# Part of the down projections as one full-precision matmul, in a recurrence-plus-experts layer on eight cores

## The chip, the cores and the metric

The kernel runs on all eight cores of one Trainium2 chip, each with an eighth of the tokens (512 of 4096) and all weights. The metric is the device time of the slowest core in microseconds, as the median of several runs. TensorE (PE in the profile) multiplies, VectorE (DVE), ScalarE (ACT) and GpSimd (POOL) work element by element, and SyncE (SP) issues the transfers.

## The reference

Every token vector has D = 128 features. After a layer norm, two branches are added to the input:

```python
xn = layernorm(x)
# branch 1: a diagonal complex recurrence over each sequence of 256
h[t] = lambda * h[t-1] + B_norm @ xn[t]
out1 = (C @ h).real + xn * D_skip
# branch 2: 64 routed experts of width 88 and a shared one of width 176
rw = route(xn)          # top 4 of 8 groups, top 8 experts, weights * 2.5
y = sum over e of (silu(xn @ Wg[e].T) * (xn @ Wu[e].T)) @ Wd[e].T * rw[:, e]
y += (silu(xn @ Sg.T) * (xn @ Su.T)) @ Sd.T
out = x + out1 + y
```

All experts are computed densely and weighted by `rw`, which is zero for those not chosen. Everything is float32.

## The kernel before, in words

**Units.** The hidden width of all experts together is cut into 46 *units*: units 0 and 1 are the shared expert (88 rows each), and units 2 to 45 each take two rows of each of the 64 experts, 128 rows. Four units form a *group* (11 groups, `i`), whose weights arrive in one transfer as three *blocks* of 128x512: block `3i` is gate, `3i+1` up, `3i+2` down. `raw_w` holds four groups as loaded, `w_parts` four groups as high and low parts.

**High and low parts.** A product of float32 numbers is made of three matmuls on a reduced-precision type (float32r): high weights by high data, low weights by high data, high weights by low data (`three_passes`, L892 to L894). The high part is a cast on ScalarE (`block_hi` L512 for weights, `hi` L546 for a unit's hidden values), the low part a subtraction, on GpSimd (`block_lo` L414, `lo` L441) or on VectorE (`block_lo` L789, `unit_lo` L794). Only the router's logits (L962) are plain float32 matmuls; a profile shows each as two MATMUL records.

**A unit.** TensorE writes gate and up to PSUM (`gate_and_up`); ScalarE makes silu of the gate (L535); VectorE multiplies up by the routing weights (`up`, L687) and by the silu (`product`, L703); ScalarE takes the high part; GpSimd or VectorE the low part; TensorE adds the down projection into `p_y` (`down`). `DOWN_TRAIL` and `HI_TRAIL` say how many units behind gate and up a unit's down and high part stand in the queues. Each engine runs its list in order, and semaphores join them. Gate banks: three, from unit 16 four; up banks: three. A bank is freed by the product (or low part) that read it.

**The head.** Warm-up matmuls on zeros run while the input loads; then norm, transposes (L885), x's high and low parts, unit 0 in halves, the logits. VectorE computes the routing, some 8 us. Until its weights have been turned (`weight_turn`, behind unit 7's gate), ScalarE copies silu and up of the first units (those below EARLY) to SBUF, where VectorE finds them later.

**The rest.** The recurrence's steps (angles, rotations, scans) stand in hand-written slots, numbered by unit, of ScalarE, VectorE and GpSimd (`recurrence`, `between`). `drive` and `join` are its matmuls. SLOT_OF says at which unit a weight block is split. SyncE loads group `i` when the low parts of group `i-4` exist. The last two units' downs and the join are made in halves of 256 columns, so that the first half can be stored early.

## Time and profile before

| what | value |
|---|---|
| median of 3 runs (128.08 to 128.66) | 128.4 us |
| the profiled execution | 127.65 us |
| span of its slowest core, core 0 | 125.9 us |
| spans of the eight cores | 122.3 to 125.9 us |
| busy on core 0: TensorE | 113.5 us, 90% |
| VectorE | 112.9 us, 90% |
| GpSimd | 93.2 us, 74% |
| ScalarE | 81.8 us, 65% |

The span goes from a core's first to its last instruction; the device time has some more around it. A busy share is an average over stages. "PEclk" in a row is the clock granted to TensorE as a share of 2.4 GHz; it has two levels, 1 and 0.5.

### The profile page before, as it was taken

To read this page: it belongs to the slowest core of one execution; us is meant where nothing else is said; L and a number is where in the kernel's file an instruction comes from. 1 tells how busy PE (TensorE), PEld (TensorE's weight loads), DVE (VectorE), ACT (ScalarE), POOL (GpSimd) and SP (SyncE) were. 2 spreads that over 40 slices of the span, in tenths; PEclk is the share of its full clock that TensorE was granted. 3 is DMA by queue.
4 is the path that set the end of the run, shared out by engine and by line. 5 is a ranking of instruction groups with operands and counts; after the bars stand their busy time and mean duration, and the time that the engine had idled before them with its cause. 6 is when DMAs were issued, how large, how long until landed. Compare 5 with 4: busy or idle time off the path is not lost.

```text
span 125.9 us, 1652 instructions; the slowest of 8 cores (122.3 to 125.9 us)
## 1 busy us (share of the span) xinstructions
PE 113.5 (90%) x468; PEld 88.0 (70%) x468; DVE 112.9 (90%) x196; ACT 81.8 (65%) x155; POOL 93.2 (74%) x87
## 2 busy tenths in 40 slices
PE   6749999999379999979999999759999999999991
PEld 2239688886147788756778887447688878888891
DVE  0752999799999999999989999999999999999972
ACT  4035999973668689657997876336578586466510
POOL 3424889999579888449569999858739999881650
PEclk9975699999955899999999999967999999999999
DMA  3999960003400606107002936000000000000002
GB/s 88 143 280 310 315 225 0 0 5 49 201 0 0 247 6 199 51 0 250 5 3 31 387 100 234 0 0 0 0 0 5 0 3 0 0 0 0 0 5 83
DMA packets 2844, 10.15 MB, mean 81 GB/s; under 512 B 315, under 2 KB 1043, under 8 KB 2835
## 3 DMA queue, kind: packets, MB, share of 16 engines
q1 hardware_dynamic: 2835, 10.04, 26.0%
q8 instruction: 4, 0.07, 0.2%
q14 instruction: 5, 0.04, 0.1%
HBM read 9.78 MB, written 0.26 MB: 80 GB/s over the span
## 4 chain that ended last, share of the span: by engine, by line
PE 57%; DVE 20%; issue 9%; ACT 6%; DMA 4%; POOL 1%; SPq 1%; DVEq 0%
PE p_y L892 6%; PE p_y L893 6%; PE p_y L894 6%; PE p_g L892 6%; PE p_u L892 5%; PE p_u L894 5%; PE p_u L893 5%; PE p_g L894 5%; PE p_g L893 5%; DVE hid L703 4%; DMA small_in<-small 4%; DVE up_w L687 2%; PE p_s L892 2%; DVE p_g L703 2%; PE p_s L894 2%
## 5 line engine op out<-in xcount | busy, mean ns | idle before, releaser
L441 POOL TENSOR_TENSOR hid_lo<-hid,hid_hi 128x512 fp32r<-128x512 f32 (+1 forms) x25 | 34.7, 1400 | 17.4 <-ACT hid_hi L546 17.3
L414 POOL TENSOR_TENSOR w_lo<-raw_w,w_hi 128x512 fp32r<-128x512 f32 x26 | 36.4, 1412 | 3.3 <-ACT w_hi L512 3.3
L535 ACT ACTIVATE p_g<-p_g 128x512 f32<-128x512 f32 x30 | 17.5, 583 | 15.1 <-PE p_g L894 15.0
L687 DVE TENSOR_TENSOR up_w<-p_u,weight_T 128x512 f32<-128x512 f32 x37 | 25.1, 680 | 0.1
L512 ACT CAST w_hi<-raw_w 128x512 fp32r<-128x512 f32 x33 | 20.6, 625 | 1.5 <-DMA raw_w<-routed 1.5
L546 ACT CAST hid_hi<-hid 128x512 fp32r<-128x512 f32 (+1 forms) x26 | 15.7, 616 | 8.8 <-DVE hid L703 8.6
L892 PE MATMUL p_y<-hid_hi,w_hi 128*128 128x512 f32 x42 | 17.2, 410 | 2.1 <-POOL hid_lo L441 2.1
L892 PE MATMUL p_g<-x_hi,w_hi 128*128 128x512 f32 x37 | 15.7, 424 | 3.4 <-DVE hid_lo L794 2.5
L892 PE MATMUL p_u<-x_hi,w_hi 128*128 128x512 f32 x44 | 17.7, 403 | 0.0
L894 PE MATMUL p_u<-x_lo,w_hi 128*128 128x512 f32 x44 | 17.6, 401 | 0.0
L893 PE MATMUL p_u<-x_hi,w_lo 128*128 128x512 f32 x44 | 17.6, 400 | 0.0
L894 PE MATMUL p_y<-hid_lo,w_hi 128*128 128x512 f32 x42 | 16.8, 401 | 0.0
L893 PE MATMUL p_y<-hid_hi,w_lo 128*128 128x512 f32 x42 | 16.8, 400 | 0.0
L893 PE MATMUL p_g<-x_hi,w_lo 128*128 128x512 f32 x37 | 14.9, 404 | 0.0
L894 PE MATMUL p_g<-x_lo,w_hi 128*128 128x512 f32 x37 | 14.9, 404 | 0.0
L703 DVE TENSOR_TENSOR p_g<-p_g,up_w 128x512 f32<-128x512 f32 x20 | 13.9, 694 | 0.5
L794 DVE TENSOR_TENSOR hid_lo<-p_g,hid_hi 128x512 fp32r<-128x512 f32 x20 | 13.6, 680 | 0.4 <-ACT hid_hi L546 0.3
L892 PEld LDWEIGHTS p_g<-x_hi,w_hi 128*128 128x128 f32 x37 | 7.2, 193 | 7.5 <-issue 4.0
L546 ACT CAST hid_hi<-p_g 128x512 fp32r<-128x512 f32 x20 | 11.8, 591 | 0.5 <-DVE p_g L703 0.5
L892 PEld LDWEIGHTS p_y<-hid_hi,w_hi 128*128 128x128 f32 x42 | 8.3, 198 | 5.0 <-POOL hid_lo L441 3.0
L894 PEld LDWEIGHTS p_u<-x_lo,w_hi 128*128 128x128 f32 x44 | 8.5, 194 | 1.9
L892 PEld LDWEIGHTS p_u<-x_hi,w_hi 128*128 128x128 f32 x44 | 8.5, 194 | 1.9
(187 smaller groups left out, 215.5 us busy)
## 6 DMA issues: line engine op xcount, KB each, us to landing
raw_w<-routed SPq DMA_DIRECT2D x10, 768.0 KB, 4.6
raw_w<-routed SPq DMA_DIRECT2D x1, 512.0 KB, 7.4
x_in<-x_tok SPq DMA_DIRECT2D x2, 128.0 KB, 2.9
raw_w<-routed SPq DMA_DIRECT2D x1, 256.0 KB, 9.3
raw_lru<-lru_mats SPq DMA_DIRECT2D x1, 256.0 KB, 10.2
x_res<-x_feat SPq DMA_DIRECT2D x1, 256.0 KB, 12.6
y_feat<-early_up SPq DMA_DIRECT2D x2, 128.0 KB, 1.7
small_in<-small SPq DMA_DIRECT2D x1, 242.0 KB, 5.4
```

What stands on the lines that cost most here:

```text
L414: pool.tensor_tensor(block_part(b, 1), raw_block(b), block_part(b, 0).bitcast(F32), ALU.subtract).then_inc(w_lo_pool, 1)
L441: pool.tensor_tensor(hid_parts[1][0:rows(u), u % RING, :], hid[0:rows(u), u % RING, :], hid_parts[0][0:rows(u), u % RING, :].bitcast(F32), ...
L512: act.copy(block_part(b, 0), raw_block(b)).then_inc(w_hi_ready, 1)
L535: act.activation(early_silus[u][0:rows(u), :] if u < EARLY else gate, gate, ACT.Silu).then_inc(silu_ready, 1)
L546: act.copy(hid_parts[0][0:rows(u), u % RING, :], hid_place(u)).then_inc(hi_ready, 1)
L687: dve.tensor_tensor(up_w[:, u % UP_RING, :], banks[UP_BANK[u]][:, :], weight_T[:, :], ALU.mult).then_inc(up_ready, 1)
L703: dve.tensor_tensor(hid_place(u), gate, other, ALU.mult).then_inc(hid_ready, 1)
L794: dve.tensor_tensor(hid_parts[1][:, u % RING, :], hid_place(u), hid_parts[0][:, u % RING, :].bitcast(F32), ALU.subtract).then_inc(lo_dve, 1)
L892: pe.matmul(out_, w_hi, m_hi, start=start, stop=False)
L893: pe.matmul(out_, w_lo, m_hi, start=False, stop=False)
L894: return pe.matmul(out_, w_hi, m_lo, start=False, stop=stop)
```

## The change

22 of the 46 units get their down projection as one plain float32 matmul straight from `raw_w` (or `raw_sdown`) and from the hidden values: units 0 and 1 and those of groups 0, 1, 5, 8 and 10 (`FULL`). Their high and low parts, and those of their down weights, are no longer made. All low parts of weights are made on GpSimd; those of units are split between GpSimd and VectorE (even units from 16 on). GpSimd also multiplies silu by up for units 0 to 4 (`pre_product`), before the routing weights exist, and VectorE then applies the weights in one instruction to units 2 to 4 (`weighted`). EARLY falls from 9 to 8. Downs start two units earlier. In the head there are three more warm-up matmuls before the transposes' input and three behind them, and unit 0's low-weight matmuls follow the logits. Two angle steps move to ScalarE and GpSimd. SyncE's load of a group waits for the last down of a full group four before it. The last product is made in halves. The helpers `wait_hid`, `wait_up`, `wait_hi` and `wait_place_free` count the semaphores by the new lists.

```diff
@@ -70,13 +70,15 @@
...
     UP_RING = 3
-    EARLY = RING + 3
-    WARM_UP = 10
+    EARLY = 8
+    PRE = 5
+    WARM_UP = 13
     LISTED = 8 + NG - TOP_GROUPS
-    HI_TRAIL = ((5, 6), (10, 5), (11, 4), (13, 3), (U, 2))
-    DOWN_TRAIL = ((9, 10), (11, 9), (12, 6), (40, 5), (U, 4))
+    HI_TRAIL = ((16, 3), (U, 2))
+    DOWN_TRAIL = ((7, 7), (9, 6), (11, 5), (15, 4), (40, 5), (U, 4))
+    FULL_GROUPS = (0, 1, 5, 8, GROUPS - 1)
     W_RING = 4
@@ -263,17 +268,17 @@
-        HEAD_BLOCKS = [0, 1, 3, 4, 6, 7, 2]
-        SLOT_OF = {5: 9, 9: 10, 10: 11, 8: 12, 12: 13, 13: 14, 11: 15, 14: 19} | {
-            b: (b // KINDS - 1) * GU + b % KINDS for b in range(5 * KINDS, BLOCKS)}
+        FULL = [u for u in range(U) if u < SC or (u - SC) // GU in FULL_GROUPS]
+        SPLIT = [u for u in range(U) if u not in FULL]
+        HEAD_BLOCKS = [0, 1, 3, 4, 6, 7]
+        SLOT_OF = {9: 7, 10: 8, 8: 9, 11: 10, 12: 12, 13: 13, 14: 15} | {
+            b: (b // KINDS - 1) * GU + b % KINDS + (b // KINDS == GROUPS - 2)
+            for b in range(5 * KINDS, BLOCKS) if b % KINDS < 2 or b // KINDS not in FULL_GROUPS}
         LATER_BLOCKS = sorted(SLOT_OF, key=SLOT_OF.get)
         BLOCK_ORDER = HEAD_BLOCKS + LATER_BLOCKS
-        FIRST_DVE_LO = FOUR_GATES
-        POOL_BLOCKS = HEAD_BLOCKS + [b for b in LATER_BLOCKS if SLOT_OF[b] >= FIRST_DVE_LO]
-        DVE_BLOCKS = [b for b in LATER_BLOCKS if b not in POOL_BLOCKS]
-        DVE_LO = [u for u in range(FIRST_DVE_LO, U - 4) if u % 4 != 3]
-        POOL_LO = [u for u in range(U - 1) if u not in DVE_LO]
+        DVE_LO = [u for u in SPLIT if u >= FOUR_GATES and u % 2 == 0]
+        POOL_LO = [u for u in SPLIT if u not in DVE_LO]
         def slot_blocks(u):
@@ -282,16 +287,34 @@
...
         def wait_block_lo(eng, b):
-            if b in POOL_BLOCKS:
-                eng.wait_ge(w_lo_pool, POOL_BLOCKS.index(b) + 1)
-            else:
-                eng.wait_ge(w_lo_dve, DVE_BLOCKS.index(b) + 1)
+            eng.wait_ge(w_lo_ready, BLOCK_ORDER.index(b) + 1)
+        def wait_hi(eng, u):
+            eng.wait_ge(hi_ready, SPLIT.index(u) + 1)
         def wait_lo(eng, u):
...
                 eng.wait_ge(lo_ready, POOL_LO.index(u) + 1)
+        def wait_hid(eng, u):
+            if u < SC:
+                eng.wait_ge(pre_ready, u + 1)
+            else:
+                eng.wait_ge(hid_ready, u - SC + 1)
+        def wait_up(eng, u):
+            eng.wait_ge(up_ready, u - PRE + 1)
+        def wait_place_free(eng, u):
+            v = u - RING
+            if v in FULL:
+                eng.wait_ge(y_done, v + 1)
+            else:
+                wait_lo(eng, v)
         def wait_bank_free(eng, u, bank):
@@ -351,8 +381,12 @@
...
-                    for kind in range(KINDS):
+                    for kind in range(2):
                         wait_block_lo(sp, (i - RAW_RING) * KINDS + kind)
+                    if i - RAW_RING in FULL_GROUPS:
+                        sp.wait_ge(y_done, last_unit(i - RAW_RING) + 1)
+                    else:
+                        wait_block_lo(sp, (i - RAW_RING) * KINDS + 2)
                 sp.dma_start(raw_w[:, i % RAW_RING, :, :],
@@ -423,24 +457,34 @@
...
                                ALU.subtract).then_inc(shared_lo_ready, 1)
-            for b in HEAD_BLOCKS[:-1]:
+            def pre_product(u):
+                pool.wait_ge(silu_ready, u + 1)
+                pool.wait_ge(early_ready, u + 1)
+                place = early_silus[u][0:rows(u), :]
+                pool.tensor_tensor(place, place, early_ups[u][0:rows(u), :], ALU.mult).then_inc(pre_ready, 1)
+            for b in HEAD_BLOCKS[:4]:
                 block_lo(b)
...
                     rates()
-                if b == 7:
-                    powers()
-                    pool.wait_ge(sdown_hi_ready, 1)
-                    pool.tensor_tensor(sdown[1][:, :, :], raw_sdown[:, :, :], sdown[0][:, :, :].bitcast(F32),
-                                       ALU.subtract).then_inc(sdown_lo_ready, 1)
-            def last_head_block():
-                block_lo(HEAD_BLOCKS[-1])
+            for u in range(PRE):
+                pre_product(u)
+            powers()
+            for b in HEAD_BLOCKS[4:]:
+                block_lo(b)
+            lru_lo()
             def lo(u):
-                pool.wait_ge(hi_ready, u + 1)
-                pool.tensor_tensor(hid_parts[1][0:rows(u), u % RING, :], hid[0:rows(u), u % RING, :],
-                                   hid_parts[0][0:rows(u), u % RING, :].bitcast(F32),
-                                   ALU.subtract).then_inc(lo_ready, 1)
+                wait_hi(pool, u)
+                pool.tensor_tensor(hid_parts[1][:, u % RING, :], hid[:, u % RING, :],
+                                   hid_parts[0][:, u % RING, :].bitcast(F32), ALU.subtract).then_inc(lo_ready, 1)
+            def clamp():
+                after(pool, angle_step, ANGLE, "less_b")
+                pool.tensor_scalar(angles[:, 2, :], angles[:, 2, :], 3.1415925, -3.1415925, ALU.min,
+                                   ALU.max).then_inc(angle_step, 1)
@@ -489,15 +533,14 @@
             def state_lo_im():
...
-            between = {0: lru_lo, 1: last_head_block, 9: gamma, 18: re_cos, 19: im_sin, 21: im_cos, 22: re_sin,
-                          29: out_re_cos, 31: out_im_sin, 33: out_re_sin, 35: out_im_cos, 37: state_lo_re,
-                          40: state_lo_im}
-            for u in range(U - 1):
+            between = {9: gamma, 15: clamp, 18: re_cos, 20: im_sin, 22: im_cos, 23: re_sin,
+                       29: out_re_cos, 31: out_im_sin, 33: out_re_sin, 35: out_im_cos, 37: state_lo_re,
+                       40: state_lo_im}
+            for u in range(EARLY - 1, U - GU):
                 if u in POOL_LO:
...
                 for b in slot_blocks(u):
-                    if b in POOL_BLOCKS:
-                        block_lo(b)
+                    block_lo(b)
                 if u in between:
@@ -595,36 +642,30 @@
             def state_hi_im():
...
-            recurrence = {11: angle, 12: turns, 23: decay_table, 17: sine, 18: cosine, 19: drive_tables, 38: state_hi_re, 41: state_hi_im}
-            DRIVE_OUT_SLOTS = [11, 13]
...
+            recurrence = {9: weight_out, 11: angle, 13: turns, 14: whole_turns, 23: decay_table, 18: sine, 19: cosine,
+                          20: drive_tables, 38: state_hi_re, 41: state_hi_im}
+            DRIVE_OUT_SLOTS = [12, 14]
             def lru_hi():
...
-            head = {0: [3], 1: [4], 2: [6], 3: [7], 6: [2]}
-            head_parts = {4: sdown_hi, 5: lru_hi}
+            head = {0: [3], 1: [4], 4: [6], 5: [7]}
             for u in range(U):
...
                 for v in trailing(u, HI_TRAIL):
-                    hi(v)
-                    if v == RING - 1:
-                        weight_out()
+                    if v in SPLIT:
+                        hi(v)
                 if u in DRIVE_OUT_SLOTS:
...
                     block_hi(b)
-                if u in head_parts:
-                    head_parts[u]()
+                if u == 6:
+                    lru_hi()
                 if u in recurrence:
                     recurrence[u]()
-            for u in range(U - 2, U):
-                hi(u)
...
         def _(dve):
@@ -687,21 +728,30 @@
...
+            def weighted(u):
+                dve.wait_ge(weight_turned, 1)
+                dve.wait_ge(pre_ready, u + 1)
+                dve.scalar_tensor_tensor(hid_place(u), early_silus[u], ROUTED_SCALE, p_s[:, :],
+                                         ALU.mult, ALU.mult).then_inc(hid_ready, 1)
             def product(u):
-                gate = early_silus[u][0:rows(u), :] if u < EARLY else banks[GATE_BANK[u]][:, :]
...
+                gate = early_silus[u] if u < EARLY else banks[GATE_BANK[u]][:, :]
+                wait_up(dve, u)
                 dve.wait_ge(silu_ready, u + 1)
-                if u >= RING:
-                    wait_lo(dve, u - RING)
-                dve.tensor_tensor(hid_place(u), gate, other, ALU.mult).then_inc(hid_ready, 1)
+                if u >= EARLY and u not in DVE_LO:
+                    wait_place_free(dve, u)
+                dve.tensor_tensor(hid_place(u), gate, up_w[:, u % UP_RING, :], ALU.mult).then_inc(hid_ready, 1)
+            def last_product():
+                u = U - 1
+                wait_up(dve, u)
+                dve.wait_ge(silu_ready, u + 1)
+                wait_place_free(dve, u)
+                for h in range(2):
+                    dve.tensor_tensor(hid_place(u)[:, half(h)], banks[GATE_BANK[u]][:, half(h)],
+                                      up_w[:, u % UP_RING, half(h)], ALU.mult).then_inc(last_hid, 1)
             def step(ins):
@@ -831,33 +866,23 @@
...
-            recurrence = {13: [(turned, "whole_turns")], 14: [(turned, "less_a")],
-                          15: [(turned, "less_b")], 16: [(turned, "clamped")],
-                          23: [(rotated, "in_re")], 26: [(rotated, "in_im")],
+            recurrence = {15: [(turned, "less_a")], 16: [(turned, "less_b")],
+                          24: [(rotated, "in_re")], 26: [(rotated, "in_im")],
                           27: [(scan, 0, 0), (scan, 0, 1)], 28: [(scan, 1, 0)], 29: [(scan, 1, 1)],
                           35: [(rotated, "h_re")], 39: [(rotated, "h_im")], 41: [(carry,)]}
-            for u in range(SC, U):
-                if u == SC:
-                    up(u)
-                if u < EARLY - 1:
-                    up(u + 1)
-                elif u >= EARLY:
-                    up(u)
+            for u in range(SC, PRE):
+                weighted(u)
+            for u in range(PRE, U):
+                up(u)
                 for f, *k in recurrence.get(u, []):
                     f(*k)
-                product(u)
+                if u < U - 1:
+                    product(u)
                 if u - 1 in DVE_LO:
                     unit_lo(u - 1)
-                for b in slot_blocks(u):
-                    if b in DVE_BLOCKS:
-                        block_lo(b)
...
+            last_product()
             dve.wait_ge(carried_ready, 1)
@@ -871,8 +896,11 @@
         def _(pe):
             pe.wait_ge(zeros_ready, 1)
-            for _ in range(WARM_UP - 2):
-                pe.matmul(p_y[:, :], zeros[:, 0:P], zeros[:, :], start=True, stop=True)
+            def warm(count):
+                for _ in range(count):
+                    pe.matmul(p_y[:, :], zeros[:, 0:P], zeros[:, :], start=True, stop=True)
+            warm(WARM_UP - 2)
@@ -885,6 +913,7 @@
...
                     last.then_inc(x_turned, 1)
+            warm(3)
             def three_passes(out_, hi_lo, moving, start, stop):
@@ -916,30 +945,40 @@
...
             def down(u):
-                if u == 0:
-                    pe.wait_ge(sdown_lo_ready, 1)
-                if u >= SC and (u - SC) % GU == 0:
+                first, last = u == 0, u == U - 3
+                if u in FULL:
+                    if u == 0:
+                        pe.wait_ge(sdown_loaded, 16)
+                    if u == SC:
+                        pe.wait_ge(first_down_loaded, 16)
+                    if u >= SC + GU and (u - SC) % GU == 0:
+                        pe.wait_ge(raw_loaded[(u - SC) // GU], 16)
+                    wait_hid(pe, u)
+                    pe.matmul(p_y[:, :], full_down(u), hid_place(u), start=first, stop=last).then_inc(y_done, 1)
+                    return
+                if (u - SC) % GU == 0:
                     wait_block_lo(pe, (u - SC) // GU * KINDS + 2)
                 wait_lo(pe, u)
-                moving = [h[0:rows(u), u % RING, :] for h in hid_parts]
-                three_passes(p_y[:, :], unit_weights(u, 2), moving, u == 0, u == U - 3).then_inc(y_done, 1)
+                moving = [h[:, u % RING, :] for h in hid_parts]
+                three_passes(p_y[:, :], unit_weights(u, 2), moving, first, last).then_inc(y_done, 1)
             def last_downs():
-                wait_lo(pe, U - 2)
+                wait_hid(pe, U - 2)
                 for h in range(2):
...
+                    pe.matmul(p_last[h][:, 0:HALF_T], full_down(U - 2), hid_place(U - 2)[:, half(h)], start=False,
+                              stop=False)
+                for h in range(2):
+                    pe.wait_ge(last_hid, h + 1)
+                    pe.matmul(p_last[h][:, 0:HALF_T], full_down(U - 1), hid_place(U - 1)[:, half(h)], start=False,
+                              stop=True).then_inc(half_done, 1)
             def drive(k):
...
                     pe.wait_ge(weight_T_ready, 1)
+                    wait_hid(pe, EARLY - 1)
                 else:
@@ -948,39 +987,41 @@
...
                 pe.wait_ge(drive_moved, 2)
-                pe.wait_ge(hid_ready, U - 2)
+                wait_hid(pe, U - 3)
                 for k in range(2):
...
-            def logits():
-                pe.wait_ge(small_loaded, 16)
-                for s in range(SUB):
-                    if s % (SUB // 2) == 0:
-                        pe.wait_ge(x_T_ready, s // (SUB // 2) + 1)
+            def logits(h):
+                pe.wait_ge(x_T_ready, h + 1)
+                for s in range(SUB)[subs(h)]:
                     last = pe.matmul(p_s[:, s * E:(s + 1) * E], x_T[:, s * P:(s + 1) * P], gate_T[:, :],
                                      start=True, stop=True)
-                last.then_inc(logits_ready, 1)
+                if h == 1:
+                    last.then_inc(logits_ready, 1)
             def first_gate_and_up():
                 pe.wait_ge(shared_hi_ready, 1)
-                pe.wait_ge(shared_lo_ready, 1)
                 for h in range(2):
...
                     for kind in range(2):
-                        for w in unit_weights(0, kind):
-                            pe.matmul(first_banks[kind][:, half(h)], w, x_hi[:, half(h)], start=False, stop=False)
-                    if h == 0:
-                        logits()
+                        pe.matmul(first_banks[kind][:, half(h)], unit_weights(0, kind)[0], x_hi[:, half(h)],
+                                  start=False, stop=False)
+                pe.wait_ge(small_loaded, 16)
+                for h in range(2):
+                    logits(h)
+                pe.wait_ge(shared_lo_ready, 1)
+                for kind in range(2):
+                    pe.matmul(first_banks[kind], unit_weights(0, kind)[1], x_hi[:, :], start=False, stop=False)
                 pe.wait_ge(x_lo_ready, 2)
...
-            DRIVE_BEHIND = [4, 8]
+            DRIVE_BEHIND = [7, 9]
```

## Rows read from the trace of the kernel before

**Rows 1.** Spans and granted clocks of two cores.
```profile
core 0: 125.9 us, clock 0.932
core 1: 122.3 us, clock 1.000
```
**Rows 2.** Timeline of TensorE, core 0: start, duration, line, out<-in, count, [idle before].
```profile
8.64 0.49 PE L974 MATMUL p_g<-x_hi,shared_hi 128*88 128x256 f32 x1 [1.57 <-POOL shared_lo L424]
...
15.10 0.40 PE L892 MATMUL p_g<-x_hi,w_hi 128*128 128x512 f32 x1
...
17.86 0.39 PE L892 MATMUL p_g<-x_hi,w_hi 128*128 128x512 f32 x1
18.08 0.39 PE L893 MATMUL p_g<-x_hi,w_lo 128*128 128x512 f32 x1
...
123.00 0.28 PE L894 MATMUL p_g<-hid_lo,w_hi 128*128 128x256 f32 x1
```
**Rows 3.** Timeline of TensorE, core 1.
```profile
11.03 0.39 PE L892 MATMUL p_g<-x_hi,w_hi 128*128 128x512 f32 x1
...
119.45 0.28 PE L894 MATMUL p_g<-hid_lo,w_hi 128*128 128x256 f32 x1
```
**Rows 4.** Stretches of core 0: length, busy of each engine, PEclk, DMA share, GB/s.
```profile
26.50:44.00 17.50, 14.80 (x50) 10.59 (x49) 17.40 (x19) 10.99 (x22) 15.05 (x12) 0.80 0.27 90
44.00:90.00 46.00, 42.60 (x176) 33.15 (x175) 45.30 (x63) 32.38 (x62) 36.72 (x29) 0.96 0.25 87
```
**Rows 5.** Waits, core 0: who waited for whom, total us, times, longest.
```profile
POOL hid_lo L441 <- ACT hid_hi L546: 17.3, 14, 3.1
...
PE p_g L892 <- DVE hid_lo L794: 2.5, 2, 2.3
```
**Rows 6.** VectorE's groups by shape (busy us, mean ns); last, L703 over 20.2 to 37.4.
```profile
L703 DVE TENSOR_TENSOR p_g<-p_g,up_w 128x512 f32<-128x512 f32 x20 | 13.9, 694 | 0.5
L794 DVE TENSOR_TENSOR hid_lo<-p_g,hid_hi 128x512 fp32r<-128x512 f32 x20 | 13.6, 680 | 0.4 <-ACT hid_hi L546 0.3
L703 DVE TENSOR_TENSOR hid<-hid,up_w 128x512 f32<-128x512 f32 x4 | 7.5, 1871 | 0.0
L789 DVE TENSOR_TENSOR w_lo<-raw_w,w_hi 128x512 fp32r<-128x512 f32 x7 | 7.3, 1048 | 0.0
...
20.20:37.40 17.20, 12.72 (x9) 0.93 0.15 47
```
**Rows 7.** ScalarE's high parts of units, by shape.
```profile
L546 ACT CAST hid_hi<-hid 128x512 fp32r<-128x512 f32 x24 | 14.5, 615 | 8.6 <-DVE hid L703 8.6
```
**Rows 8.** GpSimd's groups on core 0, then one row of core 1's timeline.
```profile
L414 POOL TENSOR_TENSOR w_lo<-raw_w,w_hi 128x512 fp32r<-128x512 f32 x26 | 36.4, 1412 | 3.3 <-ACT w_hi L512 3.3
L441 POOL TENSOR_TENSOR hid_lo<-hid,hid_hi 128x512 fp32r<-128x512 f32 x23 | 32.1, 1409 | 17.4 <-ACT hid_hi L546 17.3
...
14.23 1.30 POOL L414 TENSOR_TENSOR w_lo<-raw_w,w_hi 128x512 fp32r<-128x512 f32 x1 [0.19 <-ACT w_hi L512]
```
**Rows 9.** The logits' matmuls: core 0 twice by narrow windows and whole, then core 1.
```profile
9.57 0.31 PE L962 MATMUL p_s<-small_in,x_T 128*128 128x64 f32 x1
9.67 0.63 PE L962 MATMUL p_s<-small_in,x_T 128*128 128x64 f32 x2
...
9.57 1.80 PE L962 MATMUL p_s<-small_in,x_T 128*128 128x64 f32 x8
11.13 0.49 PE L974 MATMUL p_g<-x_hi,shared_hi 128*88 128x256 f32 x1
...
7.57 1.27 PE L962 MATMUL p_s<-small_in,x_T 128*128 128x64 f32 x8
8.65 0.33 PE L974 MATMUL p_g<-x_hi,shared_hi 128*88 128x256 f32 x1
```
**Rows 10.** DMA issues: operation, count, KB each, median us to landing.
```profile
raw_w<-routed SPq DMA_DIRECT2D x10, 768.0 KB, 4.6
```
**Rows 11.** The stretch of 8 to 15 us of core 0.
```profile
8.00:15.00 7.00, 6.36 (x24) 5.33 (x25) 4.17 (x17) 4.26 (x8) 4.28 (x7) 0.53 1.00 304
```

92 lines of the change are left out of this document (35 added, 57 removed).

## The prediction

> **What bounds the kernel now.** I read the spans first: the cores end at different times [rows 1]. The page has TensorE and VectorE both 90% busy, GpSimd 74%, ScalarE 65%. Two engines at 90% call for stages, so next the timeline of TensorE and the stretches. I call *stream* what TensorE runs from unit 2's gate to the last down projection. On core 0 it starts at 15.10 and its last matmul at 123.00 [rows 2]; on core 1 at 11.03 and 119.45 [rows 3]: 107.9 and 108.4 us. So the slowest core is the one whose stream starts last, and a time is start + stream (108.0 with its last matmul) + a tail of 2.8 (123.1 to 125.9).
>
> What fills the stream? Reduced-precision matmuls of 512 columns start 0.227 us apart at the full clock (17.86 and 18.08, repeated over the whole timeline [rows 2]). By the code, 44 units of gate and up are 264 of them, 44 downs 132, two drives 6: 402 x 0.2275 = 91.5; the join and the last two downs are 24 halves at 0.12, 2.9; the four weight transposes 0.36. That is 94.7, so 13.3 us of the stream are waits and slow clock. They lie between 26.5 and 90: there VectorE is busy 17.4 of 17.5 and 45.3 of 46 us, while TensorE has holes [rows 4]. TensorE's longest wait names VectorE's low part; GpSimd waited 17.3 us for high parts, which wait for VectorE's products in their turn [rows 5]. VectorE bounds the stream, with TensorE right behind it: a unit costs TensorE nine matmuls, 2.05 us, and VectorE an up, a product and a low part, also 2.05.
>
> **What the other engines lose.** VectorE's product with a PSUM operand takes 0.69, a low part 0.68. With both inputs in SBUF, weight low parts average 1.05 and four early products 1.87; the nine early products together took 12.7 [rows 6]. Products 0 to 4 leave VectorE, 5 to 7 stay of the costly kind (1.2 each), 8 becomes a common one: 12.7 - 3.6 - 0.7 = 8.4 less. Three `weighted` replace three ups one for one. Unit low parts fall from 21 to 9: 8.2. All seven weight low parts go: 7.3. With two angle steps, 1.8, that is some 26 of 113 us. ScalarE drops 22 high parts of units and six weight casts at 0.6 [rows 7]: 17 us. GpSimd's big instructions were 25 unit low parts, 26 weight blocks and the shared one; they become 15, 28 and five products: 52 down to 48, 1.41 each [rows 8]. So VectorE stops being the bound, and what TensorE itself must do decides.
>
> **What TensorE gains in work.** A full-precision down replaces three passes, 0.68. Only the logits' four calls are such matmuls in this trace: eight records, 64 columns each. On core 0 at half clock the eight take 1.56 (9.57 to 11.13), on core 1 at full clock 1.08 [rows 9]: 0.39 and 0.27 a call. Halving the clock adds 0.12, so at full clock only 0.12 of a call scales with it; taken wholly as streaming that is 1.9 ns a column, 0.96 for 512, with the fixed 0.15 **1.1 us**. The lower bound is two records at the reduced rate, **0.45**. One spacing decides between them: the first record starts at 9.57, the second at 9.67, so 64 columns pass in at most 0.10 at half clock, 0.8 ns a column at full; 512 columns then take 0.41 to 0.43 a record, and I take **0.86 a call**. The extreme bound, everything proportional to columns, is 0.27 x 8 = 2.16. The stream after: gate and up 60.1; 24 three-pass downs 16.4; 20 full ones 17.2; four half calls of the last two units 1.7; drives 1.4, join 1.4, transposes 0.4: **98.6**, 3.9 more than before.
> Here a rule speaks against the change. The Trainium skill ("FP8 and Floating Point Precision", TensorE Precision Notes) says that true FP32 makes four passes through the array. Four at this trace's spacing are an estimated 0.91 a call, and 22 calls would be 1.1 us more than my sum; no 512-column call of that kind is in this trace.
>
> **What waits remain** (T is the stream's start, gaps from core 1's rows). TensorE runs units 2 to 7 and the transposes to T+8.5, downs 0 and 1, unit 8, down 2, unit 9, downs 3 and 4 to T+15.6, unit 10 and down 5 to T+17.8. GpSimd finishes block 4 at T+4.5 (14.23 + 1.30 on core 1 [rows 8]); five products of 1.27 end at T+10.9, `powers` takes 1.2, blocks 6 and 7 end at T+14.7, and unit 10 wants them at T+15.6: no wait. VectorE has `weighted`(4) at T+11.6, three ups and products 4.1, ScalarE's `weight_out` 0.6, up and product(8) 1.4: T+17.7, and unit 11 takes product(8)'s bank at T+17.8. No slack; 0.5 for collisions.
> Behind that, `lo(10)` stands in GpSimd's queue ahead of later weight blocks, and its high part comes three units later (HI_TRAIL). GpSimd idles, then has lo(10), block 11, lo(11), lo(12), block 12, lo(13), block 13 at 1.4: unit 18's up (T+35.2) wants block 13 at about T+36.4, 1.2 us; unit 22's up wants block 16, 0.7. `re_sin`, now in slot 23, holds up VectorE's `in_im` in slot 26 for some 2.5; VectorE's slack leaves 0.3 of it to TensorE. Together 2.7 us of waits in place of 13.3.
> Costed at nothing: product(u) now waits for down(u-6), which TensorE issues ahead of unit u. On SyncE's queue group 4's load waits for down(5) (T+18) and group 5's for down(9) (T+26), with every later load queued behind; a load takes 4.6 [rows 10] and ScalarE wants them in slots 12 and 16, T+23.5 and T+33. The cover for group 4 is 1 us; without it ScalarE's silus, then unit 15's bank, are late by the rest. The two half products of the end (1.5 with up(45)) lie under 4.8 us of downs and join, so the tail keeps its 2.8.
>
> **The head.** Core 0's stream is late because its granted clock was 0.53 over 8 to 15, half speed (1.2 GHz) for most of it [rows 11], after TensorE had idled 1.57 us for `shared_lo` [rows 2]; core 1 started 4.1 earlier. The three matmuls behind the transposes, and `shared_lo` wanted only behind the logits, fill that gap; three more ahead of the transposes lie where TensorE waits for its input anyway. If core 0 then keeps 2.4 GHz: high halves at 7.8, logits to 9.4, unit 0 at 10.3, unit 1 at 11.7; block 1's low part comes at 12.8 (weights land at 9.5, two casts, two low parts). Start about 12.3. If it does not, 14.5. On a core like 1 the three matmuls cost 0.4. I take 12.3 for the slowest core.
>
> **Sum.** 12.3 + 98.6 + 2.7 + 2.8 = 116.4 against 125.9. The profiled execution took 127.65, 1.75 above its span, and the median of the runs is 0.75 above that: 128.4 - 9.5, **118.9**. Likeliest case: 117 to 121.
>
> **Rivals.**
> 1. *GpSimd becomes the bound* (15%). All weight low parts and five products share one queue in strict order. For: units 10 to 22 already cost 1.9, and each further low part that GpSimd is behind passes on at units 18, 22, 26 and 30. Against: 17.3 us of its waits were for high parts. Price with four more at 1.4: 124.5.
> 2. *VectorE and GpSimd block each other ahead of unit 11* (10%). Products 5 to 7 read SBUF twice while GpSimd does blocks 6, 7 and `lru_lo`. At the excess of the 1.87 row, 1.2, three cost 3.5 with no slack there: 122.4. The Trainium skill ("SBUF — State Buffer", SBUF: two separate sides) says of such a pair that whichever starts first holds the shared ports for its whole instruction and the other blocks; 1.87 against 0.69 agrees.
> 3. *The clock* (10%). The head stays at half clock (+2.2), and some 7 us at half clock, as core 0 has between 26.5 and 44 (0.80 of 17.5 [rows 4]), now fall on a stream without waits that hide them (+3.5): 124.6.
> 4. *Slower than before* (5%): the full-precision call. The gains without it are 13.3 - 2.7 + 2.8 = 13.4, over 22 calls 0.61; from 0.68 + 0.61 = 1.29 us a call the change loses. At 1.1 the result is 124; at 2.16 it is 118.9 + 22 x 1.3 = 147.5.
> 5. *The call is cheaper* (3%): 0.45 takes off 9, the other engines stopping it near 113.
>
> The forecast has 57%. The range, 116 to 124.5, holds it and most of rivals 1 to 3, leaving out about 2 in 10. Half a per cent, 0.6 us and the spread of the runs shown, is about what a measurement tells from nothing. Faster 0.94, same 0.01, slower 0.05.
>
> **What would show it.** Right: two records of 128x512 a full call, starting 0.43 apart; a stream of 101 to 102 us with under 4 us idle; VectorE 85 to 90 us busy; GpSimd the releaser at units 18 and 22 for about 1 us each; the latest stream start near 12.3. Wrong: records 0.55 or more apart; TensorE waiting over 4 us for weight low parts at units 18 to 30; a start at 14 or later; a half-clock stretch inside the stream.

## The result, and the profile after

The changed kernel is slower. Its median is 132.37 us (four runs, 131.59 to 132.85) against 128.53 us of the kernel before in the same session (four runs, 128.08 to 128.69): a ratio of 1.029, with a 95% interval of 1.022 to 1.036. Forecast was 118.9 us. The profiled execution took 132.62 us; its slowest core is core 0, with a span of 130.8 us (127.7 to 130.8 over the eight). In a few executions, whatever the kernel (one of 132.33 us of the kernel before, one of 132.16 us in x8), the four cores of one die show a lower granted clock and end some per cent later; nothing is read from them, and the ratios leave them out.

First the page: the busy times of the slowest core, and below them TensorE, VectorE and the granted clock in 40 slices of 3.3 us.

```profile
PE 115.4 (88%) x448; PEld 82.5 (63%) x448; DVE 97.6 (75%) x171; ACT 67.4 (52%) x127; POOL 84.8 (65%) x84
...
PE   6999980099999999987989999949999989999991
...
DVE  0759999969429445797368996999989958899722
...
PEclk9999998555599999999999999999999999999999
```

VectorE did lose its load, as forecast (112.9 to 97.6 us). But TensorE is empty for two slices, from about 20 to 26 us, and the clock is at half from the second of them to the third slice behind them. No such hole was in the kernel before. The stretches of core 0, cut at its edges, show it (the columns are those of [rows 4]).

```profile
11.42:18.90 7.48, 7.48 (x34) 5.93 (x32) 7.03 (x39) 7.47 (x17) 7.33 (x10) 1.00 0.77 269
18.90:26.04 7.14, 0.36 (x2) 0.00 (x0) 7.09 (x1) 2.66 (x6) 7.14 (x7) 0.72 0.00 0
26.04:44.00 17.96, 17.96 (x48) 11.14 (x48) 11.88 (x17) 5.91 (x11) 5.86 (x7) 0.73 0.09 22
44.00:90.00 46.00, 42.38 (x173) 31.87 (x172) 34.20 (x47) 29.10 (x57) 36.16 (x28) 1.00 0.22 78
```

In 18.90 to 26.04 TensorE does next to nothing, VectorE is busy 7.09 us with *one* instruction, and GpSimd is busy without a break. In the stretch behind it TensorE never pauses, but its clock is 0.73 of full: 9.7 of the 17.96 us at half. What did VectorE do for 7 us? Its timeline on core 0:

```profile
17.66 8.32 DVE L831 TENSOR_TENSOR weight<-chosen_eps,sums 128x512 f32<-128x512 f32 x1
```

TensorE's, where the transposes of `weight` begin:

```profile
26.04 1.12 PE L933 MATMUL p_s<-ident,weight 128*128 128x128 f32 x4 [6.78 <-DVE weight L831]
```

GpSimd's:

```profile
16.06 6.24 POOL L465 TENSOR_TENSOR hid<-hid,early_up 88x512 f32<-88x512 f32 x5
22.26 0.73 POOL L434 TENSOR_TENSOR cols<-cols 128x2 f32<-128x2 f32 x1
22.95 2.48 POOL L448 TENSOR_TENSOR w_lo<-raw_w,w_hi 128x512 fp32r<-128x512 f32 x2
25.39 1.73 POOL L453 TENSOR_TENSOR lru_w_lo<-raw_lru,lru_w_hi 128x512 fp32r<-128x512 f32 x1
```

And the row of VectorE in the kernel before, core 0:

```profile
19.61 0.69 DVE L781 TENSOR_TENSOR weight<-chosen_eps,sums 128x512 f32<-128x512 f32 x1
```

The same instruction, the routing weights spread over the expert rows, took 0.69 us before and takes 8.32 now (8.29 to 8.34 on all eight cores). It reads two operands in SBUF. It began while GpSimd was in its second early product and ended 0.55 us after the low part of block 7: seven GpSimd instructions went by first. TensorE's transposes need it, so TensorE stood still for 6.78 us. I call this standing of VectorE the *block*; a block with a number is one of weights.

In the kernel before, on core 0, GpSimd paused 0.18 to 0.20 us ahead of each of blocks 3, 4, 6 and 7, waiting for ScalarE's high parts; its timeline at blocks 6 and 7:

```profile
18.24 1.30 POOL L414 TENSOR_TENSOR w_lo<-raw_w,w_hi 128x512 fp32r<-128x512 f32 x1 [0.19 <-ACT w_hi L512]
19.73 1.72 POOL L414 TENSOR_TENSOR w_lo<-raw_w,w_hi 128x512 fp32r<-128x512 f32 x1 [0.19 <-ACT w_hi L512]
```

`weight` began at 19.61, in such a pause, and it was GpSimd's low part of block 7 that waited for VectorE (1.72 against 1.30). On the other seven cores `weight` met such a pause too (0.69 to 0.84 us). The five products of the changed kernel have their operands ready and leave no pause.

TensorE's three largest waits in the changed kernel, core 0 (columns as in [rows 5]):

```profile
PE p_s L933 <- DVE weight L831: 6.8, 1, 6.8
PE p_g L921 <- DVE hid_lo L836: 2.6, 3, 2.0
PE p_u L921 <- POOL w_lo L448: 2.0, 2, 1.3
```

The full-precision down projection, in the chain of work that ended last (start, duration, line, records):

```profile
48.76 0.86 PE p_y L957 x2
```

Unit 2's gate and the last matmul of core 0, in the timeline of TensorE (against [rows 2]):

```profile
11.42 0.39 PE L921 MATMUL p_g<-x_hi,w_hi 128*128 128x512 f32 x1
...
127.47 0.59 PE L973 MATMUL p_g<-hid,raw_w 128*128 128x256 f32 x2
```

So the stream began 3.7 us earlier than before and lasted 116 us where 108 was and 101.3 (98.6 + 2.7) was forecast. That stretch as a whole:

```profile
11.42:127.47 116.05, 104.73 (x406) 76.77 (x405) 90.65 (x146) 62.37 (x120) 79.29 (x67) 0.94 0.19 65
```

GpSimd's two large groups on the page (against [rows 8]), and the transfers (against [rows 10]):

```profile
L448 POOL TENSOR_TENSOR w_lo<-raw_w,w_hi 128x512 fp32r<-128x512 f32 x28 | 37.6, 1357 | 10.1 <-ACT w_hi L555 10.1
...
L480 POOL TENSOR_TENSOR hid_lo<-hid,hid_hi 128x512 fp32r<-128x512 f32 x15 | 19.6, 1312 | 20.6 <-ACT hid_hi L589 20.6
...
raw_w<-routed SPq DMA_DIRECT2D x10, 768.0 KB, 6.8
```

GpSimd has idle time to spare (30.7 us of waits for ScalarE in these two groups). The loads take 6.8 us to landing where 4.6 was, yet only 1.2 us of ScalarE's time waits for them.

### The profile page after: what moved, and what is told of

It reads as the page before. It is cut to its first block, busy times and chain, and to the rows that moved or that the text cites. A ratio compares the mean times of both kernels' runs of the same rounds, so it can differ in the third digit from the quotient of the medians.

```text
span 130.8 us, 1522 instructions; the slowest of 8 cores (127.7 to 130.8 us)
## 1 busy us (share of the span) xinstructions
PE 115.4 (88%) x448; PEld 82.5 (63%) x448; DVE 97.6 (75%) x171; ACT 67.4 (52%) x127; POOL 84.8 (65%) x84
## 4 chain that ended last, share of the span: by engine, by line
PE 42%; POOL 18%; DVE 17%; issue 9%; DMA 5%; ACT 4%; SPq 1%; DVEq 0%; POOLq 0%; ACTq 0%
PE p_y L957 12%; POOL w_lo L448 8%; POOL hid_lo L480 7%; DVE weight L831 6%; DMA raw_w<-routed 5%; PE p_u L921 4%; POOL lru L494 4%; PE p_u L923 4%; PE p_u L922 4%; PE p_g L921 3%; PE p_g L923 3%; PE p_g L922 3%; DVE route L774 2%; PE p_y L923 2%; PE p_y L921 2%
## 5 line engine op out<-in xcount | busy, mean ns | idle before, releaser
L480 POOL TENSOR_TENSOR hid_lo<-hid,hid_hi 128x512 fp32r<-128x512 f32 x15 | 19.6, 1312 | 20.6 <-ACT hid_hi L589 20.6
L921 PE MATMUL p_g<-x_hi,w_hi 128*128 128x512 f32 x37 | 19.7, 531 | 2.6 <-DVE hid_lo L836 2.6
L957 PE MATMUL p_y<-hid,raw_w 128*128 128x512 f32 x32 | 16.8, 617 | 0.0
L745 DVE TENSOR_TENSOR hid<-p_g,up_w 128x512 f32<-128x512 f32 x21 | 14.5, 688 | 0.6
L922 PE MATMUL p_g<-x_hi,w_lo 128*128 128x512 f32 x37 | 14.7, 398 | 0.0
L923 PE MATMUL p_g<-x_lo,w_hi 128*128 128x512 f32 x37 | 14.7, 398 | 0.0
L589 ACT CAST hid_hi<-hid 128x512 fp32r<-128x512 f32 x15 | 9.0, 609 | 2.3 <-DVE hid L745 2.3
L922 PEld LDWEIGHTS p_u<-x_hi,w_lo 128*128 128x128 f32 x44 | 8.6, 194 | 1.7
L922 PEld LDWEIGHTS p_g<-x_hi,w_lo 128*128 128x128 f32 x37 | 7.1, 192 | 3.8 <-issue 2.9
L921 PE MATMUL p_y<-hid_hi,w_hi 128*128 128x512 f32 x24 | 9.4, 390 | 0.0
L923 PE MATMUL p_y<-hid_lo,w_hi 128*128 128x512 f32 x24 | 9.3, 390 | 0.0
L922 PE MATMUL p_y<-hid_hi,w_lo 128*128 128x512 f32 x24 | 9.3, 389 | 0.0
```

Source lines behind the costliest of these rows:

```text
L480: pool.tensor_tensor(hid_parts[1][:, u % RING, :], hid[:, u % RING, :], hid_parts[0][:, u % RING, :].bitcast(F32), ALU.subtract).then_inc( ...
L589: act.copy(hid_parts[0][:, u % RING, :], hid_place(u)).then_inc(hi_ready, 1)
L745: dve.tensor_tensor(hid_place(u), gate, up_w[:, u % UP_RING, :], ALU.mult).then_inc(hid_ready, 1)
L921: pe.matmul(out_, w_hi, m_hi, start=start, stop=False)
L922: pe.matmul(out_, w_lo, m_hi, start=False, stop=False)
L923: return pe.matmul(out_, w_hi, m_lo, start=False, stop=stop)
```

## The experiments

The reading above gives a theory: VectorE's instructions with two operands in SBUF are kept out while GpSimd runs without a pause; the rest of the change works. Its rival is that the load moved to GpSimd, the full-precision calls or the head's new order cost the time. Each kernel is compared with the kernel before in its own session (medians 128.13 to 128.53).

**x1: one pause of GpSimd, to let `weight` through.**

```diff
             for u in range(PRE):
+                if u == 1:
+                    after(pool, routed_step, ROUTE, "weight")
                 pre_product(u)
```

> The changed kernel, with GpSimd waiting for VectorE's weight instruction (L831, 8.3 us long there) before its second early product. Theory A (that instruction reads SBUF twice and is kept out as long as GpSimd runs its queue without a pause): it takes 0.69 us again, TensorE's 6.8 us wait for it is gone, the clock stays at 1 through 20 to 40 us, the stream from unit 2's gate to the last matmul falls from 116 to about 104 us, median 120 to 122. Rival B (the stall hides lateness of GpSimd's low parts and of the full-precision downs, which return as waits further on): the instruction is short, but the stream stays above 110 and the median above 127.

Measured: five executions, 123.94 us in one and 131.35 to 132.42 in four, so the time expected did not come. `weight` took 0.69 us on every core of the profiled one, as expected. But the next VectorE instruction with two SBUF operands, the product of unit 5, now meets the same block, and which cores it hits differs from one execution to the next. In one profiled execution, VectorE's timeline on core 0:

```profile
24.18 1.11 DVE L747 TENSOR_TENSOR hid<-hid,up_w 128x512 f32<-128x512 f32 x1
```

on core 1:

```profile
24.78 7.22 DVE L747 TENSOR_TENSOR hid<-hid,up_w 128x512 f32<-128x512 f32 x1
```

GpSimd at blocks 6 and 7, first core 0, then core 1:

```profile
23.41 3.00 POOL L448 TENSOR_TENSOR w_lo<-raw_w,w_hi 128x512 fp32r<-128x512 f32 x2
...
24.02 2.51 POOL L448 TENSOR_TENSOR w_lo<-raw_w,w_hi 128x512 fp32r<-128x512 f32 x2
```

The product began 0.77 and 0.76 us behind block 6. The spans and clocks of the two:

```profile
core 0: 120.9 us, clock 0.986
core 1: 129.4 us, clock 0.947
```

Four cores with the short product had spans of 120.1 to 121.6 us, four with the long one 128.6 to 129.6. Same program, same data sizes, 8 us apart: this is the price of one blocked instruction with what follows it (core 1's TensorE waited 3.3 and 2.0 us and then ran at half clock). By their spans, four, four, one and one of the eight cores were hit in the long executions and none in that of 123.94 us; only one execution was profiled.

**x2: take one operand of `weight` out of SBUF.** The inverse of the weights' sum lies in PSUM.

```diff
-        w_sum, w_inv = (sums[:, k, :] for k in range(2))
+        w_sum = sums[:, 0, :]
...
+        w_inv = p_y[:, 0:SUB]
```

> The changed kernel with the four reciprocals of the weights' sums in PSUM instead of SBUF, so that the weight instruction has one SBUF input; no queue and no wait is changed and GpSimd runs on without a pause. Theory A: 0.7 us for the instruction, and the same or up to 1 us less than the kernel with the pause (119 to 122). Rival C (the instruction was late for another reason, a semaphore or the reciprocals themselves): it still takes 8 us and the time stays at 132.

Measured: 130.26 us, ratio 1.020 (1.008 to 1.031), 8 us over what was expected. VectorE on core 0:

```profile
17.74 0.69 DVE L832 TENSOR_TENSOR weight<-chosen_eps,p_y 128x512 f32<-128x512 f32 x1
...
23.83 6.02 DVE L746 TENSOR_TENSOR hid<-hid,up_w 128x512 f32<-128x512 f32 x1
```

With no pause of GpSimd and an operand in PSUM, `weight` is back at 0.69 us. So it is the second operand in SBUF that lets it be blocked. The product of unit 5, with both operands there, took 6.0 to 7.3 us on all eight cores. The block has moved by one instruction, as in x1.

**x3: keep TensorE busy while it waits.** Thirty matmuls on zeros stand ahead of the wait for `weight`.

```diff
             def weight_turn():
+                warm(30)
                 after(pe, routed_step, ROUTE, "weight")
```

> The changed kernel with 30 matmuls on zeros (6.5 us at full clock) ahead of TensorE's wait for the weights, so the 8.3 us instruction and the 7 us without useful matmuls stay and only TensorE's idleness goes. If the half clock that follows the idle time costs what I read from the trace (9.7 us of it after the wait on core 0, 4.9 us lost): clock 1 throughout, median 127.5 to 129. If the half-clock stretch is hidden by later waits: 132, no change.

Measured: 129.47 us (11 runs), ratio 1.009 (1.005 to 1.014), 0.5 us over the range expected. `weight` still takes 8.34 us on core 0, but the clock stays at 1.00, on every core from 12 to 76 us; a stretch of core 0:

```profile
18.00:36.00 18.00, 17.70 (x71) 9.74 (x70) 17.11 (x13) 7.95 (x15) 13.77 (x13) 1.00 0.00 1
```

In the changed kernel the clock fell to half inside the hole and stayed there 6.8 to 13.6 us, of which 3.0 to 9.7, by core, fell on TensorE's work behind it. Without that the median is 132.37 - 129.47 = 2.9 us less.

**x4: make GpSimd busy in the kernel before.** Four more GpSimd instructions of 128x512 with two SBUF operands stand ahead of block 7.

```diff
+                if b == 7:
+                    for k in range(4):
+                        pool.tensor_tensor(state_parts[k % 2][:, k // 2, :], spin[:, 0, :], spin[:, 1, :], ALU.mult)
```

> The kernel before with four extra GpSimd instructions (128x512, two SBUF inputs, output not used) ahead of weight block 7, so that GpSimd has no pause while VectorE comes to its weight instruction at 17 to 20 us. Theory A: that instruction, 0.69 us in the kernel before, grows to 4 us or more, TensorE waits for it at unit 7, and the time is 3 to 8 us longer. Rival: it keeps its 0.69 us, and the kernel is at most 2 us slower from block 7 coming 5 us later.

Measured: 133.51 us, ratio 1.040 (1.032 to 1.048). My expectation for `weight` missed: it took 1.74 us on core 0 and 0.81 on core 2, and the products beside the four new instructions got in at every boundary. The long block came 10 us later, at an early product of VectorE, 6.6 to 6.8 us on every core:

```profile
29.86 6.79 DVE L708 TENSOR_TENSOR hid<-hid,up_w 128x512 f32<-128x512 f32 x1
```

So a busy GpSimd makes such a block in the kernel before as well. But back-to-back instructions of GpSimd are not enough to predict *which* VectorE instruction is kept out.

**x5: the head's edits alone, in the kernel before.** Warm-up matmuls, logits and `shared_lo` are as in the changed kernel; all else is as before.

```diff
-    WARM_UP = 10
+    WARM_UP = 13
@@
+            for _ in range(3):
+                pe.matmul(p_y[:, :], zeros[:, 0:P], zeros[:, :], start=True, stop=True)
@@
-                        for w in unit_weights(0, kind):
-                            pe.matmul(first_banks[kind][:, half(h)], w, x_hi[:, half(h)], start=False, stop=False)
-                    if h == 0:
-                        logits()
+                        pe.matmul(first_banks[kind][:, half(h)], unit_weights(0, kind)[0], x_hi[:, half(h)],
+                                  start=False, stop=False)
...
+                for h in range(2):
+                    logits(h)
+                pe.wait_ge(shared_lo_ready, 1)
+                for kind in range(2):
+                    pe.matmul(first_banks[kind], unit_weights(0, kind)[1], x_hi[:, :], start=False, stop=False)
```

> The kernel before with the edits of the head alone: thirteen warm-up matmuls for ten, three more behind the transposes, the logits behind the high halves, the shared low halves later. Nothing of the low parts, the products or the full-precision matmuls is changed. Theory (the head is sound; the loss of the changed kernel lies in VectorE's blocked instructions): no granted clock under full speed between the first gate and the products, TensorE's last starts of the stream come down from 15.1 us towards 12.3, `weight` stays at 0.7 us, and since VectorE's routing comes no earlier than before, at most those 2 to 3 us are won: 126.0 us (125.3 to 128.0). Rival (the head edits harm): the logits come later, with them the whole routing chain, and the time is over 129.

Measured: 126.2 us, ratio 0.986 (0.980 to 0.993). The head is a gain of 2.0 us. The slowest core's stretch of 8 to 15 us, at 0.53 in [rows 11], is now at full clock:

```profile
8.00:15.00 7.00, 6.77 (x37) 5.26 (x38) 5.33 (x25) 5.06 (x10) 4.28 (x8) 1.00 1.02 322
```

**x6: no VectorE instruction with two SBUF operands in the head.** `w_inv` is in PSUM as in x2, GpSimd makes all eight early products (units 5 to 7 behind blocks 6 and 7), VectorE applies the weights from PSUM and writes `weight_T` itself.

```diff
-    PRE = 5
+    PRE = 8
@@
-            for u in range(PRE):
+            for u in range(5):
                 pre_product(u)
-            powers()
             for b in HEAD_BLOCKS[4:]:
                 block_lo(b)
+            for u in range(5, PRE):
+                pre_product(u)
+            powers()
             lru_lo()
...
```

> The changed kernel with no VectorE instruction of two SBUF inputs and 512 columns left ahead of unit 8: the inverse of the sums lies in PSUM (so `weight` has one operand there), GpSimd makes all eight early products (the last three behind blocks 6 and 7), VectorE multiplies all of them by the routing weight in PSUM, and makes `weight_T` itself. Theory (the blocked instructions are those of VectorE that read two operands in SBUF while GpSimd runs on): no VectorE instruction over 1.5 us before 30 us on any core, no half clock between 18 and 36 us, all cores' spans 119.5 to 122.5, and 122.8 us (121.5 to 124.5) in every execution. Rival (GpSimd's load is what costs): three products more on GpSimd bring blocks and low parts later, TensorE waits 2 to 4 us more for GpSimd than in the changed kernel at units 9 to 12, and the time is over 126.

Measured: 123.0 us (six runs, 122.88 to 123.18), ratio 0.962 (0.959 to 0.965), in every execution. GpSimd has *more* to do than in the changed kernel (87.9 us busy against 84.8), and the kernel is 9.4 us faster. That rules GpSimd's load out as the cause. No VectorE instruction before 50 us lasts over 1.4 us on any core, and the clock is 1.00 from the first gate to 77 us.

**x7: the early products back on VectorE**, all low parts of weights still on GpSimd, full-precision calls kept.

```diff
-    PRE = 5
+    PRE = 2
@@
-            for u in range(SC, PRE):
-                weighted(u)
+            for u in range(PRE):
+                dve.wait_ge(silu_ready, u + 1)
+                dve.wait_ge(early_ready, u + 1)
+                place = early_silus[u][0:rows(u), :]
+                dve.tensor_tensor(place, place, early_ups[u][0:rows(u), :], ALU.mult).then_inc(pre_ready, 1)
...
```

> The changed kernel with its early products given back to VectorE (two of the shared units, six of the routed ones), all weight low parts still on GpSimd, 22 down projections still full-precision. Theory: without the five products GpSimd waits for ScalarE's high parts as before, so `weight` gets in within 2 us on every core and TensorE isn't stopped for 7 us there; the products of units 2 to 7, which have two operands in SBUF, are still behind blocks 6 and 7 and the low part of the state's weights at most, 1 to 4 us in all; 125.5 us (123.5 to 127.5), faster than before. Rival (the low parts and the full-precision calls are what costs, wherever the products are made): it stays at 130 or more.

Measured: 127.66 us, ratio 0.996 (0.993 to 0.999), 0.2 us slower than the upper end expected. GpSimd again pauses for ScalarE, and `weight` takes 0.69 us on every core. But VectorE's eight products then hold up unit 11's gate:

```profile
33.07 0.52 PE L915 MATMUL p_g<-x_hi,w_hi 128*128 128x512 f32 x1 [2.49 <-DVE hid L736]
```

So moving all eight early products to GpSimd, without the block, is worth 127.66 - 123.0 = 4.7 us.

**x8: GpSimd waits only for itself.** Ahead of each early product, blocks 6 and 7 and `lru_lo`, it waits for its own instruction before.

```diff
             def pre_product(u):
+                if u == 0:
+                    pool.wait_ge(w_lo_ready, 4)
+                else:
+                    pool.wait_ge(pre_ready, u)
```

> The changed kernel in which GpSimd, ahead of each of its early products, of blocks 6 and 7 and of the low part of the state's weights, waits for the end of its own instruction before; no other engine is waited for. Theory (VectorE is kept out because GpSimd's next instruction is there at once): the short pause lets `weight` and the product of unit 5 in within about 2 us on every core, no half clock after it, GpSimd's stretch lasts some 1 to 2 us longer, 123.5 us (122 to 126). Rival (VectorE needs more than a moment in which GpSimd rests, or is kept out for another reason): `weight` still takes 6 us or more and the time is 130 or more.

Measured: 124.19 us as the median of 124.33, 123.88, 132.16 and 124.05; ratio 0.971 (0.966 to 0.975), as expected. VectorE's timeline on core 0:

```profile
17.70 1.74 DVE L840 TENSOR_TENSOR weight<-chosen_eps,sums 128x512 f32<-128x512 f32 x1
...
24.73 1.29 DVE L754 TENSOR_TENSOR hid<-hid,up_w 128x512 f32<-128x512 f32 x1
```

and GpSimd's:

```profile
16.24 7.07 POOL L468 TENSOR_TENSOR hid<-hid,early_up 88x512 f32<-88x512 f32 x5
```

Nothing is moved and no other engine is waited for; GpSimd only draws breath, its five products take 7.07 us in place of 6.24 (0.45 of it while VectorE goes first), and 8.2 us of the loss are gone. `weight` took 1.73 to 1.75 us on all eight cores and the product of unit 5 took 1.28 or 1.29.

**x9, x10, x11: the forecast waits of the stream, on top of x6.** x9 puts a unit's low part in GpSimd's queue where ScalarE makes its high part; x10 makes VectorE's scans one to a unit; x11 has both.

```diff
-            for u in range(EARLY - 1, U - GU):
-                if u in POOL_LO:
-                    lo(u)
+            for u in range(EARLY - 1, U):
+                for v in trailing(u, HI_TRAIL):
+                    if v in POOL_LO:
+                        lo(v)
@@
-                          27: [(scan, 0, 0), (scan, 0, 1)], 28: [(scan, 1, 0)], 29: [(scan, 1, 1)],
+                          27: [(scan, 0, 0)], 28: [(scan, 0, 1)], 29: [(scan, 1, 0)], 30: [(scan, 1, 1)],
```

> The kernel of x6 with one edit: in GpSimd's queue a unit's low part stands where ScalarE makes its high part (two or three units later), not at the unit itself, so blocks 11 to 13 no longer stand behind the low part of unit 10. Theory (the waits forecast for units 18 and 22, 1.2 and 0.7 us, come from that order and add to the time): TensorE's waits for weight low parts fall from 2.0 us to under 0.5, and the time from 0.957 of the kernel before to 0.945 (0.935 to 0.952). Rival (the waits only move: the low parts of units then come later and TensorE waits for them, or for the scans at 76 us): the waits in all stay the same and the time is within 0.5% of x6's.

> The kernel of x6 with one edit: VectorE's four scans go one to a unit (units 27 to 30) instead of two in unit 27 and one each in 28 and 29. Theory (TensorE's longest wait of the stream, 1.9 us for the low part of unit 26 at 76 us, comes from VectorE's late in_im followed by two scans in one slot; in the prediction that row of waits stood with 0.3): the wait falls to 0.7 or less, the half clock behind it is gone on every core, the time is 0.7 to 1.5% below x6's ratio to before. Rival (VectorE is behind there by all its work together): the wait moves to unit 29 or 30 and nothing is won.

> Both edits in one. Theory: the gains add up, 0.930 to 0.945 of the kernel before (119.5 to 121.5 us), near the 118.9 that was forecast for the change; TensorE's waits in the stream under 1.5 us. Rival: something else is late next (ScalarE's high parts, GpSimd's rotation), waits over 3 us stay, and the time is 122 or more.

Measured: x9 119.49 us, ratio 0.935 (0.928 to 0.942); x10 121.92 us, 0.954 (0.948 to 0.961); x11 118.51 us, 0.926 (0.920 to 0.932), the fastest of all. x9 won 3.5 us where some 1.5 were expected: the waits for weight low parts are gone (at most 0.3 us is left), and with them, on seven of eight cores, the wait of 1.9 us for `hid_lo` at 76 us and the half clock behind it. x10 won 1.1 us, but cut that wait only to 1.3 or 1.4 on seven cores, where 0.7 or less was expected. x11's six executions took 118.28 to 118.55 us in four; in the two others, 120.81 and 124.13 us, one core alone was longer, and neither was profiled. TensorE's waits in x6, core 6, its slowest:

```profile
PE p_g L924 <- DVE hid_lo L834: 2.3, 2, 1.9
PE p_u L924 <- POOL w_lo L449: 2.0, 2, 1.3
```

and in x11, core 1, its slowest (the wait for `zeros` is that of the very start):

```profile
PE p_y L905 <- DVE zeros L671: 1.2, 1, 1.2
PE p_y L925 <- POOL hid_lo L483: 1.2, 2, 0.8
PE p_g L925 <- DVE hid L744: 0.3, 1, 0.3
```

**x12: the two order edits in the changed kernel**, with the block left in.

> The changed kernel with only the two order edits (GpSimd's low parts of units two or three units later, VectorE's scans one to a unit); its early products, `weight` and the operands in SBUF are as in the changed kernel. Theory (the blocked `weight` and the order of the low parts and scans are separate losses that add): the order edits took 4.5 us off x6 and take 3.5 to 4.5 off here, 128.0 to 129.0 us, within 1% of the kernel before, `weight` still over 8 us; so the block by itself eats the whole gain. Rival (the block upstream hides what the order edits win, as TensorE's late units find their low parts already made): under 2 us are won, 130.5 or more.

Measured: 129.13 us (10 runs), just over the upper end expected, ratio 1.010 (1.005 to 1.015); `weight` took 8.31 us. The order edits win 3.2 us here and 4.5 on x6, so the losses add, nearly. Between x12 and x11 lies 129.13 - 118.51 = 10.6 us: what the head costs with its blocked VectorE, against x6's head, in a kernel otherwise in order.

## Why the prediction was wrong

The failed step is this sentence, and with it rival 2: "VectorE has `weighted`(4) at T+11.6". It took for granted that `weight` would be ready as before, 0.69 us after the sums. With T = 11.42, `weighted`(4) should have come at 23.0 (on core 0 of x1, where nothing is blocked, it began at 22.86); VectorE began even its first `weighted` at 27.20. `weight` took 8.32 us, a cost that the sum did not have at all. Step by step:

- **The head: right.** Slowest start forecast 12.3; unit 2's gate started at 12.32 on core 2, the latest, and at 11.42 on core 0, and x5 alone won 2.0 us.
- **The full-precision call: right.** 0.86 us forecast, 0.86 measured. The reading of the 64-column records [rows 9] by their spacing, not their durations, gave it. On the four passes of true FP32 (the Trainium skill, "FP8 and Floating Point Precision", TensorE Precision Notes) the trace agrees: 0.86 is four times 0.215, where the reduced matmuls start 0.227 to 0.23 apart.
- **VectorE relieved: right.** 97.6 us busy, of which 7.6 are the blocked instruction's standing time: 90 of its own, forecast 85 to 90.
- **Waits at units 18 and 22: the first right, the second not.** Forecast 1.2 and 0.7. TensorE's two waits for weight low parts on core 0 are these:

```profile
59.83 0.50 PE L921 MATMUL p_u<-x_hi,w_hi 128*128 128x512 f32 x1 [1.32 <-POOL w_lo L448]
...
105.77 0.50 PE L921 MATMUL p_u<-x_hi,w_hi 128*128 128x512 f32 x1 [0.64 <-POOL w_lo L448]
```

The first is unit 18's up. Unit 22's, near 69 us, did not wait; the second wait is twenty units behind the first, at unit 38, which no term named. That the two add up to the forecast sum is luck. x9 shows the cause of both, the place of the units' low parts in GpSimd's queue.
- **`in_im` and the scans: mis-sized.** Forecast 0.3, measured 1.9 to 2.0 us, at 76 us in x6, where a stretch of half clock can follow it (77.0 to 80.4 on core 6). I had counted the lateness of `in_im` against VectorE's mean slack, and not the two scans behind it in the same slot. x10, which only spreads the scans, cut the wait to 1.4 and won 1.1 us; x9, which only moves low parts in GpSimd's queue, took it away on seven cores of eight, so that queue has the larger share.
- **Unit 11: about right where it can be seen**, 0.5 forecast, 1.0 on core 0 of x1 and 0.3 in x6.
- **VectorE and GpSimd in the head: wrong, by 6.8 us of standing and some 3 of half clock.** Rival 2 had the mechanism. It had it at another place (products 5 to 7, not `weight`), gave it 10%, and priced it at 1.2 us an instruction; in x2, where `weight` gets through, the product of unit 5 alone took 6.0 to 7.3. Rival 4 had the direction, slower than before, but from the call's price, which was as forecast.
- **The rest of the sum: 1.7 us short.** On core 0 the stream's 116.05 us are 104.73 of work and 11.3 of waits. Half clock for 9.7 us adds 4.9 to the work, which leaves 99.8 where 98.6 stood; the waits are 6.8 for `weight` and 4.5 where 2.7 stood. So the stream's 14.7 us too many are 6.8 + 4.9 + 1.8 + 1.2. The tail was 3.3 (127.47 to 130.8) where 2.8 stood.

With the block taken away and the order mended, x11's slowest core comes out near the forecast sum: unit 2's gate at 12.07 us, the last matmul at 113.39, span 116.7, against 12.3, 113.6 and 116.4; its median is 118.51 against 118.9. Its stream:

```profile
12.07:113.39 101.32, 99.83 (x406) 74.25 (x405) 80.01 (x145) 61.96 (x119) 81.85 (x70) 1.00 0.21 74
```

This agreement is in part luck. x11 has three more products on GpSimd and two orders changed, so it isn't the kernel that was forecast: it waits 1.5 us where 2.7 stood, and that makes up for the 1.7 by which work and tail were short. x6, without the block but with the forecast's orders, took 123.0 us, 4.1 over the forecast, and the two order edits together won 4.5 where the sum had 2.2 for what they remove (1.2, 0.7 and 0.3). So, as far as x6 shows it, the prediction would have been low by some 4 us without the block too, though inside its range of 116 to 124.5.

How could the block have been seen? The row of four products with a mean of 1871 ns in [rows 6] was read as 1.87 each. The kernel's own timeline of core 0 before has them one by one; here are three:

```profile
24.46 0.68 DVE L703 TENSOR_TENSOR hid<-hid,up_w 128x512 f32<-128x512 f32 x1
...
25.66 3.69 DVE L703 TENSOR_TENSOR hid<-hid,up_w 128x512 f32<-128x512 f32 x1
...
29.88 2.43 DVE L703 TENSOR_TENSOR hid<-hid,up_w 128x512 f32<-128x512 f32 x1
```

0.68, 3.69, 2.43: not a price per instruction but waits of different lengths. Cores 5 and 7 have the same two (3.68 and 2.42); on the other five no early product took over 1.8 us. The 3.69 was let in at 28.8, after three GpSimd instructions. An instruction that waits behind three gives no reason to expect that it will not wait behind seven. The rule that I quoted there (the Trainium skill, "SBUF — State Buffer", SBUF: two separate sides) has whichever starts first hold the ports for its whole instruction while the other blocks; the row of 8.32 us against GpSimd instructions of 1.25 shows a longer wait than that, and the measurement decides. The right question was: which VectorE instructions ahead of TensorE's next wait read SBUF twice, and does GpSimd still pause there? It would have turned up `weight` at once.

## What to carry to other kernels

Before giving GpSimd work, list VectorE's instructions with two SBUF operands in that stretch and ask whether GpSimd still pauses among its own; those pauses, though they look like waste, were what let `weight` in here. An operand in PSUM takes VectorE out of the contest (0.69 for 8.32 us), and a GpSimd that waits for itself nearly does (1.74). Never price a contested instruction by its group's mean: look at the longest one, and at what would follow if a still longer one stood on the path that sets the end. And an idle TensorE cost twice here, once standing (6.8 us) and once at half clock (2.9).
